# First stage of a four-stage graph network: value bias from PSUM on VectorE, value low parts on GpSimd, input split from PSUM, calls reordered

### What does this kernel compute?

```python
for l in range(2):
    m_left  = einsum('bsh,oh->bso', h, W_left[l])
    m_right = einsum('bsh,oh->bso', h, W_right[l])
    u_left  = einsum('bih,bjh->bij', h, m_left) / sqrt(384)
    u_right = einsum('bih,bjh->bij', h, m_right) / sqrt(384)
    u = u_left * adj_tri + u_left * diag_mask + u_right * swapaxes(adj_tri, 1, 2)
    e = exp(u) * adj
    attention = e / (sum(e, axis=2, keepdims=True) + 1e-10)
    h_lin = einsum('bsh,oh->bso', h, W_lin[l]) + b_lin[l]      # the values and their bias
    ctx = attention @ h_lin
    h = relu(layer_norm(ctx, ln_a[l], ln_b[l]))
x = layernorm(x + h)
```

### What was edited?

The value bias is no longer a matmul. It is loaded broadcast over all partitions, and VectorE adds it while it takes each value job out of PSUM into a new fp32 tile `v_f`, which frees the bank. ScalarE makes the high part from `v_f`, and GpSimd the low part (`v_f` minus high). For the next visit's input, the high part is now made by ScalarE: for layer 0 straight from the transposes in PSUM, with VectorE subtracting it from PSUM too, for layer 1 from `h_f` behind the Relu. VectorE makes the input's low part ahead of masking the scores. The order of calls changes: GpSimd computes the deviation ahead of the residual; ScalarE's relu of the output comes ahead of the exponential; VectorE sums the closed visit first, and handles output variance last.

```diff
--- before.py
+++ after.py
@@ -166,10 +166,7 @@
         w_count = [count + 1 for count in shared.loads]
         w_hi = m.sb("w_hi", [3 * L, KC, H], F32R)
         w_lo = m.sb("w_lo", [3 * L, KC, H], F32R)
-        b_raw = m.sb("b_raw", [L, H])
-        b_rnd = m.sb("b_rnd", [L, H], F32R)
-        b_parts = m.sb("b_parts", [L, H], F32R)
-        ones = m.sb("ones", [P], F32R)
+        bl_rows = m.sb("bl_rows", [L, H])
         a_cols = m.sb("a_cols", [KC])
         b_cols = m.sb("b_cols", [KC])
         a_row = m.sb("a_row", [H])
@@ -186,6 +183,7 @@
         h_lo = [m.sb(f"h_lo{p}", [KC, GB, S], F32R) for p in range(2)]
         g_hi = m.sb("g_hi", [KC, 2, GB, S], F32R)
         g_lo = m.sb("g_lo", [KC, 2, GB, S], F32R)
+        v_f = m.sb("v_f", [GB, H])
         v_hi = m.sb("v_hi", [GB, HE], F32R)
         v_lo = m.sb("v_lo", [GB, HE], F32R)
         um = m.sb("um", [GB, 2, S])
@@ -231,6 +229,8 @@
         h_ready = m.sem("h_ready")
         pj_ready = m.sem("pj_ready")
         hi_ready = m.sem("hi_ready")
+        vh_ready = m.sem("vh_ready")
+        lo_ready = m.sem("lo_ready")
         pj_taken = m.sem("pj_taken")
         us_ready = m.sem("us_ready")
         um_ready = m.sem("um_ready")
@@ -279,9 +279,7 @@
         @block.sync
         def _(sp):
             def constants():
-                sp.wait_ge(dconst, 1)
-                sp.dma_start(b_raw[0:1], b_lin.unsqueeze(0)).then_inc(c_loaded, 16)
-                sp.dma_start(b_raw[32:33], b_lin.unsqueeze(0)).then_inc(c_loaded, 16)
+                sp.dma_start(bl_rows[:], b_lin.partition_broadcast(P)).then_inc(c_loaded, 16)
                 sp.dma_start(a_cols[:], ln_a_cols[0]).then_inc(c_loaded, 16)
                 sp.dma_start(b_cols[:], ln_b_cols[0]).then_inc(c_loaded, 16)
                 sp.dma_start(a_row[:], ln_a[L - 1].partition_broadcast(P)).then_inc(c_loaded, 16)
@@ -334,7 +332,7 @@
 
         @block.gpsimd
         def _(pool):
-            pool.wait_ge(c_loaded, 16 * 6)
+            pool.wait_ge(c_loaded, 16 * 5)
 
             def open_visit(it, l, p, v):
                 if l == 0:
@@ -362,6 +360,10 @@
                 pool.wait_ge(t4_ready, 2 * it + p + 1)
                 pool.tensor_tensor(y[p][:], t4[:], xres[p][:], ALU.add).then_inc(y_ready, 1)
 
+            def take_lo(b, v):
+                pool.wait_ge(vh_ready, GB * v + b + 1)
+                pool.tensor_tensor(v_lo[:, b, 0:H], v_f[:, b], v_hi[:, b, 0:H].bitcast(F32), ALU.subtract).then_inc(lo_ready, 1)
+
             def out_norm(it, p):
                 pool.wait_ge(yv_ready, 2 * it + p + 1)
                 pool.tensor_tensor(yr[p][:], yv[:], mhalf_c[:], ALU.pow).then_inc(yr_ready, 1)
@@ -371,17 +373,18 @@
                 pi, pl, pp = prev_of(it, k)
                 ni, nl, np_ = next_of(it, k)
                 done = k < 2 and not first(it)
+                if has_prev:
+                    deviation(v - 1)
                 if done:
                     residual(it - 1, k)
-                if has_prev:
-                    deviation(v - 1)
                 if has_prev and pl == L - 1:
                     affine(pi, pp, v - 1)
+                take_lo(0, v)
+                take_lo(1, v)
                 if has_next:
                     open_visit(ni, nl, np_, v + 1)
                 if done:
                     out_norm(it - 1, k)
-
             open_visit(0, 0, 0, 0)
 
             def last():
@@ -405,20 +408,25 @@
                     act.wait_ge(adjt_stored[p], 16 * it + 16)
                     act.activation(adj_t[p][:], tp[:, :, H:512], ACT.Copy).then_inc(adjt_ready, 1)
                     for b in range(GB):
-                        i = act.activation(h_f[:, :, b, :], tp[:, b, 0:H].rearrange("p (c s) -> p c s", c=KC), ACT.Copy)
+                        i = act.activation(h_hi[p][:, :, b], tp[:, b, 0:H].rearrange("p (c s) -> p c s", c=KC), ACT.Copy)
                 else:
                     for c in range(KC):
                         i = act.activation(h_f[:, c], tp[:, :, c * P:(c + 1) * P], ACT.Relu,
                                            bias=b_cols[:, c:c + 1], scale=a_cols[:, c:c + 1])
-                i.then_inc(f_ready, 1)
+                    i.then_inc(f_ready, 1)
+                    act.wait_ge(f_ready, 2 * it + p + 1)
+                    i = act.activation(h_hi[p][:], h_f[:], ACT.Copy)
+                i.then_inc(hh_ready, 1)
 
             def take_hi(j, v):
                 act.wait_ge(pj_ready, JOBS * v + j + 1)
-                if j < KC:
-                    i = act.activation(g_hi[:, j], pj[:, j % RING, :].rearrange("p (w b s) -> p w b s", w=2, b=GB), ACT.Copy)
-                else:
-                    i = act.activation(v_hi[:, j - KC, 0:H], pj[:, j % RING, 0:H], ACT.Copy)
-                i.then_inc(hi_ready, 1)
+                act.activation(g_hi[:, j], pj[:, j % RING, :].rearrange("p (w b s) -> p w b s", w=2, b=GB),
+                               ACT.Copy).then_inc(hi_ready, 1)
+
+            def take_v_hi(b, v):
+                act.wait_ge(pj_taken, JOBS * v + KC + b + 1)
+                after(act, cx_ready, v)
+                act.activation(v_hi[:, b, 0:H], v_f[:, b], ACT.Copy).then_inc(vh_ready, 1)
 
             def close_visit(v):
                 act.wait_ge(rden_ready, v + 1)
@@ -437,6 +445,10 @@
                 after(act, y_ready, g)
                 act.activation(t4[:], t3[:], ACT.Relu).then_inc(t4_ready, 1)
 
+            def exps(v):
+                act.wait_ge(ua_ready, v + 1)
+                act.activation(e_s[:], ua[:], ACT.Exp, scale=1.0 / TEMPER).then_inc(e_ready, 1)
+
             def half(it, k, has_prev, has_next):
                 v = n * it + k
                 pi, pl, pp = prev_of(it, k)
@@ -446,22 +458,20 @@
                     close_visit(v - 1)
                 take_hi(1, v)
                 take_hi(2, v)
+                if has_next:
+                    open_visit(ni, nl, np_, v + 1)
+                take_v_hi(0, v)
+                if has_prev and pl == L - 1:
+                    relu(pi, pp)
+                exps(v)
+                if first(it) and k % 2 == 0 and k // 2 < L - 1:
+                    split_weights(k // 2 + 1)
+                take_v_hi(1, v)
                 if k < 2:
                     keep_x(it, k, v)
-                take_hi(3, v)
-                if has_next:
-                    open_visit(ni, nl, np_, v + 1)
-                act.wait_ge(ua_ready, v + 1)
-                act.activation(e_s[:], ua[:], ACT.Exp, scale=1.0 / TEMPER).then_inc(e_ready, 1)
-                take_hi(KC + 1, v)
-                if has_prev and pl == L - 1:
-                    relu(pi, pp)
-                if first(it) and k % 2 == 0 and k // 2 < L - 1:
-                    split_weights(k // 2 + 1)
-
             split_weights(0)
             open_visit(0, 0, 0, 0)
-            act.wait_ge(c_loaded, 16 * 6)
+            act.wait_ge(c_loaded, 16 * 5)
             halves(act, L, half, lambda: close_visit(n * NIT - 1))
 
         @block.vector
@@ -469,33 +479,50 @@
 
             for p in range(2):
                 dve.engine_nop().then_inc(adjt_stored[p], 16)
-            dve.memset(b_raw[:], 0.0).then_inc(dconst, 1)
-            dve.tensor_copy(ones[:], shared.ones_f[:]).then_inc(dconst, 1)
             dve.memset(v_hi[:, :, H:HE].bitcast(F32), 1.0).then_inc(dconst, 1)
             dve.memset(v_lo[:, :, H:HE].bitcast(F32), 0.0).then_inc(dconst, 1)
-            dve.memset(b_parts[:].bitcast(F32), 0.0).then_inc(dconst, 1)
             def split_weights(slots):
                 for w in slots:
                     dve.wait_ge(w_hi_done, w + 1)
                     dve.tensor_tensor(w_lo[:, w], raw[:, w], w_hi[:, w].bitcast(F32), ALU.subtract).then_inc(w_ready, 1)
 
-            def open_hi(p, v):
-                dve.wait_ge(f_ready, v + 1)
-                dve.tensor_copy(h_hi[p][:], h_f[:]).then_inc(hh_ready, 1)
-
-            def open_lo(p, v):
+            def open_lo(l, p, v):
                 dve.wait_ge(hh_ready, v + 1)
-                dve.tensor_tensor(h_lo[p][:], h_f[:], h_hi[p][:].bitcast(F32), ALU.subtract).then_inc(h_ready, 1)
+                if l == 0:
+                    for b in range(GB):
+                        i = dve.tensor_tensor(h_lo[p][:, :, b], tp[:, b, 0:H].rearrange("p (c s) -> p c s", c=KC),
+                                              h_hi[p][:, :, b].bitcast(F32), ALU.subtract)
+                else:
+                    i = dve.tensor_tensor(h_lo[p][:], h_f[:], h_hi[p][:].bitcast(F32), ALU.subtract)
+                i.then_inc(h_ready, 1)
 
             def take_lo(j, v):
-                dve.wait_ge(hi_ready, JOBS * v + j + 1)
-                if j < KC:
-                    i = dve.tensor_tensor(g_lo[:, j].rearrange("p w b s -> p (w b s)"), pj[:, j % RING, :],
-                                          g_hi[:, j].bitcast(F32).rearrange("p w b s -> p (w b s)"), ALU.subtract)
-                else:
```

(90 more changed lines are left out.)

### What did one profiled run look like?

One profiled execution on the slowest core, in us unless ns is written; L12 is line 12 of the kernel. 1 busy time (PEld: TensorE's weight loads), 2 busy tenths in 40 slices (PEclk: granted clock), 3 DMA queues, 4 the chain that ended last, 5 costly groups with the idle time before them and its releaser, 6 DMA issues. The chain is left out here.

```text
span 3118.8 us, 66783 instructions
## 1 busy us (share of the span) xinstructions
PE 2948.3 (95%) x22144; PEld 2867.8 (92%) x22144; DVE 2425.6 (78%) x5618; ACT 1843.3 (59%) x4851; POOL 1295.2 (42%) x1346
## 2 busy tenths in 40 slices
PE   8999999999969999999999996999999996999997
PEld 8999999999969999999999996888888885999997
DVE  6877778788775667666666666999999997788887
ACT  4444444444435666666666664777777775667676
POOL 1324233232323445445445442333333332667675
PEclk9999999999989999999999998999999998999999
DMA  3110111101011100110110110211111111122221
GB/s 129 33 47 29 43 38 40 39 29 52 29 47 46 42 29 24 39 32 24 35 34 25 35 34 28 71 35 47 37 45 37 45 41 39 51 66 63 64 66 54
DMA packets 123289, 135.84 MB, mean 44 GB/s; under 512 B 8015, under 2 KB 123227, under 8 KB 123229
## 3 DMA queue, kind: packets, MB, share of 16 engines
q1 hardware_dynamic: 123228, 135.07, 13.8%
HBM read 80.51 MB, written 54.53 MB: 43 GB/s over the span
## 5 line engine op out<-in xcount | busy, mean ns | idle before, releaser
L147 PE MATMUL g_pj<-g_w_hi,g_h_hi 128*128 128x384 f32 x2112 | 720.0, 341 | 4.4 <-DVE g_v_lo L1154 4.4
L147 PE MATMUL g_pj<-g_w_hi,g_h_lo 128*128 128x384 f32 x2112 | 712.6, 337 | 0.0
L147 PE MATMUL g_pj<-g_w_lo,g_h_hi 128*128 128x384 f32 x2112 | 484.2, 337 | 0.0
L147 PEld LDWEIGHTS g_pj<-g_w_hi,g_h_hi 128*128 128x128 f32 x2112 | 399.2, 189 | 8.3 <-DVE g_v_lo L1154 8.3
L147 PEld LDWEIGHTS g_pj<-g_w_hi,g_h_lo 128*128 128x128 f32 x2112 | 398.6, 189 | 0.0
L147 PEld LDWEIGHTS g_pj<-g_w_lo,g_h_hi 128*128 128x128 f32 x2112 | 379.0, 188 | 0.0
L1513 POOL TENSOR_TENSOR mh_a_s<-mh_e_s,mh_rd 128x512 f32<-128x512 f32 x192 | 194.4, 1041 | 421.4 <-DVE mh_rd L1663 421.4
L1154 DVE TENSOR_TENSOR g_v_lo<-g_pj,g_v_hi 128x384 fp32r<-128x384 f32 x384 | 209.4, 553 | 168.1 <-ACT g_v_hi L1003 166.7
L1571 ACT ACTIVATE mh_e_s<-mh_a_s,mh_nb 128x128 f32<-128x128 f32 x768 | 297.3, 396 | 7.9 <-DVE mh_nb L1645 7.9
L147 PE MATMUL g_pj<-g_h_hi,g_w_hi 128*128 128x256 f32 x1152 | 289.7, 281 | 2.4 <-DVE g_h_hi L484 2.4
L147 PE MATMUL g_pj<-g_h_hi,g_w_lo 128*128 128x256 f32 x1152 | 289.2, 281 | 0.0
(11 more groups left out here) (200 smaller groups left out, 8382.6 us busy)
## 6 DMA issues: line engine op xcount, KB each, us to landing
x<-o SPq DMA_DIRECT2D x96, 384.0 KB, 2.7
xin<-x SPq DMA_DIRECT2D x96, 384.0 KB, 3.5
xin<-in_x SPq DMA_DIRECT2D x32, 384.0 KB, 3.6
out_x<-o SPq DMA_DIRECT2D x32, 384.0 KB, 2.8
adjin<-in_adj SPq DMA_DIRECT2D x64, 128.0 KB, 3.2
adjin<-adj_t SPq DMA_DIRECT2D x64, 128.0 KB, 3.2
adj_t<-g_adj_t SPq DMA_DIRECT2D x32, 128.0 KB, 2.7
raw<-in_L_gnn_W_left SPq DMA_DIRECT2D x3, 576.0 KB, 4.5
```

The costliest lines, as they stand in the source:

```text
L147: last = pe.matmul(out, a, b, start=(first and i == 0), stop=(close and i == len(products) - 1))
```

### How fast was the old version?

| what | value |
| --- | --- |
| median of three runs | 3120.92 us (3120.79 to 3123.1) |
| the profiled execution, its own time | 3120.46 us |
| its span in the profile | 3118.8 us |
| TensorE busy over the span | 2948.3 us (95%) |
| VectorE, ScalarE, GpSimd busy | 78%, 59%, 42% |
| TensorE busy from 200 to 400 us (first stage) | 200.00 of 200 us, granted clock 1.00 |
| VectorE, ScalarE, GpSimd busy from 200 to 400 us | 157.55, 90.21, 58.23 us |
| ScalarE copy of a 128x768 tile, at 419.18 us | 0.84 us |
| VectorE rounding copy of the input (128x768), at 430.29 us | 0.56 us |
| GpSimd residual add (128x768), at 406.19 us | 1.87 us |

### What did the forecast say?

TensorE was taken to bound the first stage. Per loop step, minus 1.4, plus 2.5, 0.7 and 0.2 gave plus 2.0 us; times 16 about plus 30, less setup, shaded to plus 17: 3138 us, range 3100 to 3162.

### What happened to the run time?

The edit cost 2.5% of the run time.

The changed kernel takes 3198.47 us (median of four runs, 3197.94 to 3199.18) against 3120.86 us before (median of four): the ratio is 1.0247, with a 95% interval of 1.0235 to 1.0259. It is 78 us slower, where 3138 us and at most 3162 us were forecast. The direction was right and the size was not.

The account below looks back on a forecast made before the run.

Parts of the forecast that it names:

- That TensorE bounds the stage, so that any column taken from it is a gain and any late operand a loss: First stage: TensorE never idles between 60 and 900 us at full granted clock, so its columns and operand times set the time.
- Removing 128 bias matmuls gains 22 us: TensorE, first stage: 128 x 0.173 us saved, about 22 us, or 1.4 us for each loop step of four visits.
- The input's chain: Relu, low part, mask, exponential, split: about 0.7 us of TensorE idle in visits before a layer-two visit, 0.1 in the others.
- The residual add holds up VectorE's `g_se`: GpSimd's add behind the deviation stretches VectorE's small operation; scores wait about 1.2 us in two visits of four, 2.5 per step.
- No cost for the low part of the values on GpSimd: GpSimd's new subtraction for the values: the prediction lists no term for it.
- the small tensor_scalar: VectorE's operation using the deviation, expected to meet GpSimd's add; one such stretched from 0.17 to 1.51 us in the trace.
- the sum before shading: Per loop step minus 1.4, plus 2.5, 0.7 and 0.2: plus 2.0 us; times 16 about plus 30, less the setup.
- Shading the sum from plus 30 to plus 17 for slack that might have been missed: Whole kernel: the summed loss of about 30 us, less the setup, was lowered to plus 17 us for possibly missed slack.

### Why the forecast had the direction and not the size

The measured outcome: the change took the first stage of a four-stage kernel from a TensorE that never idles to one that idles 8% of the time, and the kernel from 3121 to 3198 us. **The main cause is GpSimd's new subtraction that makes the low part of the values.** It reads two SBUF tiles, runs 0.86 us in the same moment as VectorE's last subtraction ahead of the product of attention and values (`g_e_lo`, the low part of the masked exponentials, two SBUF tiles too), and stretches that from 426 to 1004 ns on average, in every visit. In one visit of four the same subtraction for the first graph also stretches the sum of the masked scores (`g_ua`), from 0.43 to 1.17 us. With the subtraction of both graphs left out the kernel took 3152.58 us, 46 of the 78 us less; with the same subtraction done for nothing, into a tile that nobody waits for, it took 3197.22 us. So it is the instruction's presence beside VectorE that costs, and not the wait for its result.

The Trainium skill states this rule, in "SBUF — State Buffer", section "SBUF: two separate sides": VectorE and GpSimd share a pair of SBUF ports as an exclusive lock. Of a VectorE instruction with two SBUF inputs and a GpSimd one that reads SBUF, the one that starts first has the pair for its whole instruction, and the other is blocked. The trace agrees in the main: `g_e_lo` ends 0.28 us behind GpSimd's end, which is less than its own 0.43 us, so that not quite all of it waits. VectorE's bias add, with one operand in PSUM, takes 0.56 us inside a GpSimd instruction on two SBUF tiles and 0.55 outside one.

The second cause is the order of two GpSimd calls. The residual add (1.85 us) now starts right behind the deviation, and VectorE's two-column `g_se`, which turns the deviation into the norm's scale, is held until the add ends: 1.8 instead of 0.17 us in two visits of four. With only that order put back the kernel took 3171.13 us, 27 us less. The two effects do not add: 46 and 27 us alone, 51 together. With both gone the kernel took 3147.20 us, in part because the residual add, let go early by the relu that was moved ahead of the exponential, then ran beside `g_ua`, the sum of the masked scores, and held that for 2.05 instead of 0.43 us in one visit of four.

Point by point:

- **That TensorE bounds the stage, so that any column taken from it is a gain and any late operand a loss.** The second half is right: the visits grew by 79 us in all, TensorE idles 8% of the stage where it never idled, and the granted clock stays at 1.00. The first half did not hold: columns taken from it turned into waits, as the next point shows.
- **Removing 128 bias matmuls gains 22 us.** This term was mis-sized for the old kernel: with the bias matmul alone left out of it the gain was 6 us. The 0.173 us between two starts was read rightly, but TensorE had been taking the input's low part 0.06 us behind its end, no later than when it waits for it, and without the bias matmul it waited longer. A TensorE that is busy 100% says nothing of how much slack its operands have. What the term is worth in the new order no run separates. With both collisions gone, the one visit of four without any wait takes 13.72 us where it took 13.98: 0.26 us of the forecast 0.35.
- **The input's chain (ScalarE's copy, the low part ahead of the mask) costs 0.7 us in two visits of four, hidden in one of them.** Right in kind and about in size. With GpSimd's new subtraction left out, TensorE still waited about 0.5 us for `g_e_lo` in just these two visits, and in both of them: 1.0 us in a loop step where 0.7 was forecast. But the order itself was no mistake in this kernel: the old order of mask and low part put back in it made it 39 us slower, since the mask's sum then fell beside GpSimd's first subtraction and the low part came late for the next projection.
- **The residual add holds up VectorE's `g_se`.** Right in mechanism, and forecast from a single pair of lines, a two-column instruction of 1.51 us that ended with a GpSimd add. Forecast: 1.2 us in two visits of four, 2.5 in a loop step. Measured: with the residual add ahead of the deviation again the kernel took 27 us less, which is 1.7 us in a loop step, so that this term was too large.
- **No cost for the low part of the values on GpSimd.** This is the step that failed. The forecast priced the input's chain and the residual add and put the new GpSimd instruction at nothing, without a reason; the only VectorE instruction that it took to be held was the small tensor_scalar. A subtraction of two SBUF tiles is held as well. The term was forecast at nothing and is worth 46 us when left out. What the sum did price came out close in total: with the subtraction left out the kernel took 3152.58 us, 32 us more than before, where the sum before shading was about plus 30. That closeness is partly luck, since the residual term was too large, and the gain from the bias matmuls too.
- **Shading the sum from plus 30 to plus 17 for slack that might have been missed.** The wrong way, and no slack was found that would bear it out: at the input's low part the kernel before had none. Unshaded, the forecast would still have been 47 us short.

### What carries over to other kernels?

Before work moves to GpSimd, list which VectorE instructions of two SBUF operands, which SBUF copies and which tensor_scalars will run in the same moment, and add what is then left of GpSimd's duration to those on the critical chain; an instruction with an operand in PSUM escaped it here. A GpSimd call that is freed earlier is not harmless either: it falls on another VectorE instruction, so removing one collision can make the next. And when TensorE is busy throughout, measure the distance between each operand's end and its use before counting removed matmuls as gain: here an operand with no slack (0.06 us from its end to its use) turned 22 us into 6.

### What did the runs show of the hardware?

- A VectorE tensor_tensor with two SBUF operands (128x256, 426 ns alone) and a GpSimd tensor_tensor on SBUF hardly overlap. When GpSimd started first, VectorE's ended 0.28 us behind it, 0.15 less than its own 0.43 us. Other held instructions keep about the same 0.15 us: the two-column tensor_scalar (0.17 us alone) ended 0.03 us behind GpSimd's add, and in the kernel before, the input's rounding copy (128x768, 0.56 alone) took 1.03 us and ended 0.42 us behind GpSimd's add:

```profile
401.03 1.84 POOL L358 TENSOR_TENSOR g_t<-g_t,g_b_row 128x768 f32<-128x768 f32 x1
402.26 1.03 DVE L484 CAST g_h_hi<-g_h_f 128x768 fp32r<-128x768 f32 x1 [1.07 <-ACT g_h_f L408]
```

- It works in both directions. GpSimd's 128x384 subtraction takes 0.86 us beside the held `g_e_lo` and 1.38 us when VectorE's 128x768 subtraction was already running:

```profile
404.47 0.96 DVE L496 TENSOR_TENSOR g_h_lo<-g_h_f,g_h_hi 128x768 fp32r<-128x768 f32 x1 [0.65 <-ACT g_h_hi L418]
...
404.93 1.38 POOL L365 TENSOR_TENSOR g_v_lo<-g_v_f,g_v_hi 128x384 fp32r<-128x384 f32 x1 [5.00 <-ACT g_v_hi L429]
```

VectorE's ends at 405.43, and GpSimd's 0.88 us later, at 406.31.

- VectorE's instructions with an operand in PSUM are not touched. The bias add (128x384) takes 0.56 us inside GpSimd's multiply:

```profile
430.06 1.84 POOL L354 TENSOR_TENSOR g_t<-g_tn,g_a_row 128x768 f32<-128x768 f32 x1 [1.38 <-DVE g_tn L551]
...
431.10 0.56 DVE L508 TENSOR_TENSOR g_v_f<-g_pj,g_bl_rows 128x384 f32<-128x384 f32 x1 [0.27 <-PE g_pj L147]
```

- Nor are VectorE's batch-norm statistics, which read one SBUF tile: two of 128x384 take 1.01 us in the kernel before, inside a GpSimd multiply from 413.02 to 414.86 and at 427.52, where GpSimd is idle.

```profile
413.02 1.84 POOL L356 TENSOR_TENSOR g_t<-g_tn,g_a_row 128x768 f32<-128x768 f32 x1 [1.39 <-DVE g_tn L524]
413.53 1.01 DVE L531 BATCH_NORM_STATS2 g_ystats<-g_y 128x6 f32<-128x384 f32 x2
```
